# Two convolutions with batch norms: eight more nested chunks, and eight chunks measured on ScalarE

### What does this kernel compute?

```python
def _quant_ste(x, bits):
    n = float(2 ** (bits - 1) - 1)
    s = jnp.max(jnp.abs(x)) + 1e-12
    xq = jnp.round(x / s * n) / n * s
    return x + jax.lax.stop_gradient(xq - x)
...
identity = x
out = _qconv(x, w1)          # 3x3, 128 -> 128 channels, padding 1
out = _bn(out, gamma1, beta1)  # mean and variance over images and pixels
out = jax.nn.relu(out)
out = _qconv(out, w2)
out = _bn(out, gamma2, beta2)
out = out + identity
return jax.nn.relu(out)
```

### Which lines change?

The second chunk (c = 1) of the images 1, 5, 9, ..., 29 is nested as well, which makes 69 nested chunks. In the same eight images VectorE no longer measures the first chunk. ScalarE reads it twice instead, once for the sum and once for the sum of squares about a pivot, after its copies of the third and the fourth chunk; the passes write to places of `q` that nothing reads. In image 30 GpSimd turns the sums of the eight chunks into sets of count, mean and squares with five small operations, and VectorE aggregates them with four. Left out of the diff are the places of the new small buffers, the four new semaphores and a memset of weights.

```diff
@@ -39,9 +39,11 @@
 CN = CP * W
 CN2 = CP * W2
 
-NESTED = [(p, c) for p in range(1, B) for c in (0, 2) if (p, c) != (B - 1, 2)]
+ONE_BY_ACT = range(1, B - 1, 4)
+NESTED = [(p, c) for p in range(1, B) for c in (0, 1, 2) if (p, c) != (B - 1, 2) and (c != 1 or p in ONE_BY_ACT)]
 BY_ACT = (0, 1)
-COUNTED = B * CH - len(BY_ACT)
+COUNTED = B * CH - len(BY_ACT) - len(ONE_BY_ACT)
+COUNTED_HERE = ((B - 1) * CH - len(ONE_BY_ACT)) * HW // CH
 HALVES = ((0, 30), (30, H))
 FIRST = ((0, 16), (16, 30), (30, H))
 FIRST_PAIRS = ((0, 0, CP), (0, CP, 2 * CP), (1, 0, 2 * CP))
...
@@ -314,6 +323,10 @@
 
             return (p - 1) * CH + 2 * h + 2
 
+        def by_act_to(p):
+
+            return sum(n <= p for n in ONE_BY_ACT)
+
         def odd_free(f):
 
             p, c = NESTED[f - 2]
...
@@ -341,6 +354,8 @@
                 j = slot_b(p)
                 sp.wait_ge(stored[j], (p // SLOTS + 1) * 16)
                 sp.wait_ge(aggregated, p + 1)
+                if p in ONE_BY_ACT:
+                    sp.wait_ge(one_measured, 2 * by_act_to(p))
                 sp.dma_start(ring[:, j, :], x_d[:, image_at(p + SLOTS), :]).then_inc(x_loaded[j], 16)
 
             for p in range(B - SLOTS):
...
@@ -421,8 +436,20 @@
                     pool.wait_ge(q_ready, halves_before(p + 1)[0] + h + 1)
                     pool.wait_ge(shared_done, half_free(p + 1, h))
                     add_cols(p + 1, h, 0, PAIRS // 2 + 1)
-                    if (p + 1, c - 1) in NESTED:
-                        add_cols_odd(p + 1, c - 1)
+                    for quarter in (c - 1, c):
+                        if (p + 1, quarter) in NESTED:
+                            add_cols_odd(p + 1, quarter)
+                if (p, c) == (B - 2, 0):
+                    pool.wait_ge(one_measured, 2 * len(ONE_BY_ACT))
+                    nc.gpsimd.tensor_tensor(act_powers, act_sets[:, :, 1], act_sets[:, :, 1], ALU.mult).then_inc(powers_ready, 1)
+                    nc.gpsimd.memset(act_sets[:, :, 0:1], float(2 * CN)).then_inc(count_set, 1)
+                    pool.wait_ge(powers_ready, 1)
+                    nc.gpsimd.tensor_scalar(act_powers, act_powers, -1.0 / (2 * CN), None, ALU.mult).then_inc(powers_ready, 1)
+                    pool.wait_ge(pivot_ready, 1)
+                    nc.gpsimd.tensor_scalar(act_sets[:, :, 1], act_sets[:, :, 1], 1.0 / (2 * CN), triples[:, 0, 1:2],
+                                            ALU.mult, ALU.add).then_inc(act_sets_ready, 1)
+                    pool.wait_ge(powers_ready, 2)
+                    nc.gpsimd.tensor_tensor(act_sets[:, :, 2], act_powers, act_sets[:, :, 2], ALU.add).then_inc(act_sets_ready, 1)
             pool.wait_ge(measured, len(BY_ACT))
             for k in range(len(BY_ACT)):
                 own_set = last_sets[:, 3 * k:3 * k + 3]
...
@@ -588,6 +615,8 @@
                     act.wait_ge(x_loaded[slot_b(p)], 16 * loads_b(p))
                 if h == 0 and p >= 2:
                     act.wait_ge(own_done, (p - 1) * CH)
+                    if p - 2 in ONE_BY_ACT:
+                        act.wait_ge(one_measured, 2 * by_act_to(p - 2))
                 nc.scalar.activation(pixels(p, lo, hi), pixels_in(p, lo, hi), ACT.Identity,
                                      bias=v("raised"), scale=v("x_steps")).then_inc(q_ready, 1)
 
...
@@ -600,6 +629,20 @@
                 idle = q[:, (B - 2) % 2].rearrange("p h w -> p (h w)")[:, 2 * at * CN:2 * (at + 1) * CN]
                 return nc.scalar.activation(idle.rearrange("p (x n) -> p x n", x=4), sums_of_y1, (ACT.Identity, ACT.Square)[n],
                                             bias=v("minus_pivot"), accum_out=sums[:, at:at + 1])
+
+            def measure_one(p, n):
+
+                k = by_act_to(p) - 1
+                act.wait_ge(combined, p * CH + 1)
+                act.wait_ge(own_done, p * CH + 2)
+                act.wait_ge(pivot_ready, 1)
+                if 2 * k + n > 0:
+                    act.wait_ge(one_measured, 2 * k + n)
+                used_rows = q[:, p % 2, 1:PAIRS - 1, :].rearrange("p h (k c) -> p (h k) c", k=2)
+                unread = used_rows.rearrange("p (x j) c -> p x j c", x=4)[:, :, 0:2 * CP - 1:2, 0:W2]
+                nc.scalar.activation(unread, y1_chunk(p * CH).rearrange("p x (j c) -> p x j c", c=W2),
+                                     (ACT.Identity, ACT.Square)[n], bias=v("minus_pivot"),
+                                     accum_out=act_sets[:, k, 1 + n:2 + n]).then_inc(one_measured, 1)
 
             act.wait_ge(cleared, 2)
             act.wait_ge(rate_ready, 1)
...
@@ -620,6 +663,8 @@
                         quantize(1, 1)
                     elif p > 0 and c < 2 and p + 1 < B:
                         quantize(p + 1, c)
+                    elif p in ONE_BY_ACT:
+                        measure_one(p, c - 2)
                     elif p == B - 1 and c == 1:
                         act.wait_ge(own_done, (B - 1) * CH)
                         act.wait_ge(pivot_ready, 1)
...
@@ -795,16 +841,32 @@
             def aggregate_others():
 
                 dve.wait_ge(aggregated, B - 1)
-                nc.vector.memset(others[:, 0:1], float((B - 1) * HW))
+                nc.vector.memset(others[:, 0:1], float(COUNTED_HERE))
                 for k in range(len(BY_ACT)):
                     nc.vector.memset(last_sets[:, 3 * k:3 * k + 1], float(2 * CN))
                 link(nc.vector.bn_aggr(others[:, 1:3], triples[:, 0:B - 1, :].rearrange("p b s -> p (b s)")))
-                link_later(nc.vector.tensor_scalar(others[:, 2:3], others[:, 2:3], float((B - 1) * HW), None, ALU.mult))
+                link_later(nc.vector.tensor_scalar(others[:, 2:3], others[:, 2:3], float(COUNTED_HERE), None, ALU.mult))
+
+            def aggregate_by_act():
+
+                dve.wait_ge(aggregated, B - 2)
+                dve.wait_ge(act_sets_ready, 2)
+                dve.wait_ge(count_set, 1)
+                nc.vector.memset(others_by_act[:, 0:1], float(len(ONE_BY_ACT) * 2 * CN))
+                link_later(nc.vector.tensor_tensor(triples[:, 0:B - 2, 2], triples[:, 0:B - 2, 2], triples[:, 0:B - 2, 0],
+                                                   ALU.mult))
+                link(nc.vector.bn_aggr(others_by_act[:, 1:3], act_sets.rearrange("p b s -> p (b s)")))
+                link_later(nc.vector.tensor_scalar(others_by_act[:, 2:3], others_by_act[:, 2:3],
+                                                   float(len(ONE_BY_ACT) * 2 * CN), None, ALU.mult))
 
             def aggregate(p):
-                dve.wait_ge(counted, (p + 1) * CH)
+                dve.wait_ge(counted, (p + 1) * CH - by_act_to(p))
+                own_sets = stats[:, p % 2, 2:] if p in ONE_BY_ACT else stats[:, p % 2]
                 nc.vector.bn_aggr(triples[:, p, 1:3],
-                                  stats[:, p % 2].rearrange("p c s -> p (c s)")).then_inc(aggregated, 1)
+                                  own_sets.rearrange("p c s -> p (c s)")).then_inc(aggregated, 1)
+                if p == 0:
+                    dve.wait_ge(aggregated, 1)
+                    nc.vector.tensor_scalar(v("minus_pivot"), triples[:, 0, 1:2], -1.0, None, ALU.mult).then_inc(pivot_ready, 1)
 
             def scale2_of(mean, var):
 
...
@@ -831,19 +893,19 @@
                 combine(g)
                 if g >= B * CH - CH + len(BY_ACT):
                     count(g)
-                elif 0 < g <= B * CH - CH:
+                elif 0 < g <= B * CH - CH and not (c == 1 and p in ONE_BY_ACT):
                     count(g - 1)
                 if c == 1 and p > 0:
                     aggregate(p - 1)
                     if p == B - 1:
                         aggregate_others()
+                if (p, c) == (B - 2, 2):
+                    aggregate_by_act()
                 if c % 2 == 1 and p + 1 < B:
                     add_half(p + 1, c // 2)
 
                 if c == 0 and UNITS <= p < UNITS + 4:
                     dve.wait_ge(step, links[0])
-                    if p == UNITS:
-                        nc.vector.tensor_scalar(v("minus_pivot"), triples[:, 0, 1:2], -1.0, None, ALU.mult).then_inc(pivot_ready, 1)
                     link_later(unit_steps(0, v("gamma1_abs"), v("x_step"), 1.0)[p - UNITS]())
             dve.wait_ge(counted, COUNTED)
             dve.wait_ge(step, links[0])
```

More of the change, by code:

```diff
@@ L156, in build_program @@
         KEPT = used[0]
-        sets = small(2 * CH * 2 * 6 + B - TAILS + TAILS * TAIL)
+        sets = small(2 * CH * 2 * 6 + 6 + 3 * len(BY_ACT) + 4 * len(ONE_BY_ACT))
         stats = sets[:, 0:2 * CH * 2 * 6].rearrange("p (m c s) -> p m c s", m=2, s=6)
-        x_max = sets[:, 2 * CH * 2 * 6:]
-        others = sets[:, 2 * CH * 2 * 6:2 * CH * 2 * 6 + 3]
+        x_max = sets[:, 2 * CH * 2 * 6:2 * CH * 2 * 6 + B - TAILS + TAILS * TAIL]
+        others, others_by_act = (sets[:, 2 * CH * 2 * 6 + 3 * k:2 * CH * 2 * 6 + 3 * k + 3] for k in range(2))
         LAST = (CH + len(BY_ACT)) * 2 * 6 - 3 * len(BY_ACT)
-        last_sets = sets[:, LAST:2 * CH * 2 * 6 + 3]
```

(11 more changed lines are left out.)

### What does the profiler show before the change?

The page is one execution under the profiler, slowest core; times in us unless marked ns, Lnnn a source line. Parts: engine busy times, 40 slices in busy tenths (PEclk is TensorE's granted clock), DMA queues, the critical chain, the costliest instruction groups (busy, mean ns, idle before and its releaser), DMA issues.

```text
span 594.9 us, 10888 instructions; the slowest of 8 cores (590.3 to 594.9 us)
## 1 busy us (share of the span) xinstructions
PE 397.7 (67%) x4314; PEld 304.8 (51%) x4314; DVE 508.2 (85%) x836; ACT 277.3 (47%) x382; POOL 281.4 (47%) x268
## 2 busy tenths in 40 slices
PE   0000000000499999999999999999999987888810
PEld 0000000000258778878778878778888656655510
DVE  1199997767879999999999999999999976687584
ACT  0000000000036675766657566675756476676655
POOL 4000000000048999999999999999999600000000
PEclk9999999999999999999999999999999999899965
DMA  8999999999903999999999993000000289999998
GB/s 238 319 331 327 343 340 333 334 334 330 312 9 150 262 318 340 318 328 327 317 321 322 326 312 136 1 2 1 1 2 2 44 262 319 339 338 339 332 361 307
DMA packets 18482, 148.34 MB, mean 249 GB/s; under 512 B 2176, under 2 KB 3712, under 8 KB 8064
## 3 DMA queue, kind: packets, MB, share of 16 engines
q1 hardware_dynamic: 17568, 146.26, 74.6%
q10 hardware_dynamic: 864, 1.39, 0.9%
HBM read 113.92 MB, written 33.72 MB: 248 GB/s over the span
## 4 chain that ended last, share of the span: by engine, by line
PE 64%; DMA 21%; DVE 8%; issue 3%; ACT 2%; POOL 0%; another core or an unknown queue 0%; ACTq 0%; DVEq 0%
PE psum L524 22%; DMA ring<-x 16%; PE psum L476 15%; PE psum L558 12%; PE psum L474 8%; DMA ring<-gamma_rows 4%; PE psum L506 4%; DVE ring L711 3%; ACT ring L649 2%; PE psum L512 2%; PE psum L456 2%; DVE ring L748 1%; DVE taps_and_x L917 1%; DVE q L777 0%; DVE ring L785 0%
## 5 line engine op out<-in xcount | busy, mean ns | idle before, releaser
L415 POOL TENSOR_TENSOR ring<-ring 128x392 f32<-128x392 f32 (+1 forms) x128 | 183.5, 1434 | 28.3 <-ACT ring L618 24.9
L591 ACT ACTIVATE q<-ring,numbers 128x1680 uint16<-128x1680 f32 (+1 forms) x62 | 106.4, 1717 | 123.3 <-DVE numbers L754 123.3
L524 PE MATMUL psum<-q,taps_and_x 128*128 128x196 f16 x1512 | 153.6, 249 | 0.1
L396 POOL TENSOR_TENSOR ring<-q 128x420 f16<-128x420 f16 (+1 forms) x65 | 59.9, 921 | 164.1 <-DVE q L777 164.1
L524 PEld LDWEIGHTS psum<-q,taps_and_x 128*128 128x128 f16 x1512 | 132.9, 96 | 0.3 <-DVE by_image L785 0.3
L792 DVE BATCH_NORM_STATS2 ring<-ring 128x6 f32<-128x392 f32 x252 | 129.2, 552 | 0.1
L785 DVE CUSTOM_DVE_ANT_1 ring<-psum,ring 128x784 f32<-128x784 f32 x128 | 122.4, 956 | 2.6 <-POOL ring L415 2.5
L711 DVE TENSOR_REDUCE ring<-ring 128x1 f32<-128x3136 f32 x29 | 97.9, 3416 | 18.8 <-DMA ring<-x 18.8
L613 ACT COPY ring<-psum 128x392 f32<-128x392 f32 x128 | 62.2, 486 | 102.5 <-PE psum L476 99.2
L456 PE MATMUL psum<-w_t 128*128 128x384 f16 x92 | 19.2, 353 | 113.7 <-DVE ring L748 113.2
L476 PE MATMUL psum<-u,taps_and_x 128*128 128x392 f16 x256 | 85.3, 333 | 0.2 <-DVE u L766 0.2
(11 more groups left out here) (105 smaller groups left out, 309.8 us busy)
## 6 DMA issues: line engine op xcount, KB each, us to landing
ring<-x SPq DMA_DIRECT2D x46, 1568.0 KB, 37.0
y_spill<-ring SPq DMA_DIRECT2D x17, 1568.0 KB, 14.7
ring<-y_spill SPq DMA_DIRECT2D x15, 1568.0 KB, 24.2
ring<-x SPq DMA_DIRECT2D x12, 392.0 KB, 25.3
ring<-x_own SPq DMA_DIRECT2D x3, 1568.0 KB, 37.8
out<-ring SPq DMA_DIRECT2D x12, 392.0 KB, 5.2
ring<-y_spill SPq DMA_DIRECT2D x2, 784.0 KB, 8.5
ring<-w ACTq DMA_DIRECT2D x2, 576.0 KB, 21.4
```

The source lines that it names most:

```text
L415: nc.gpsimd.tensor_tensor(here[:, 0:2 * rows].rearrange("p (r k) n -> p r k n", k=2), here[:, 2:4].rearrange("p (r k) n -> p r k n", r=1). ...
L524: mm = pe.matmul(bank, w1_t[:, ODD_ROW * row + 5 * k + weight, :], rows(c, row + 2 * k)[:, :, AT_COL[at_col]:AT_COL[at_col] + W2], start=( ...
L591: nc.scalar.activation(pixels(p, lo, hi), pixels_in(p, lo, hi), ACT.Identity, bias=v("raised"), scale=v("x_steps")).then_inc(q_ready, 1)
```

### How long did it take before?

| | |
|---|---|
| time, median of 3 | 592.34 us (592.3 to 592.82) |
| profiled execution, its own time | 596.64 us |
| span of its slowest core | 594.9 us |
| busy over the span | PE 397.7 us (67%), DVE 508.2 (85%), ACT 277.3 (47%), POOL 281.4 (47%) |
| busy within 200 to 240 us | PE 40.00, DVE 40.00, ACT 27.33, POOL 36.65 |
| L415, sum on GpSimd | 1.86 us with two rows, 1.05 with one |
| L613 and L618, copies on ScalarE | 0.49 us, and 0.49 (nested) or 0.34 |
| L792, `bn_stats` on VectorE | 0.55 us each, two for a chunk |
| L591, L640, passes on ScalarE over half an image | 1.6 to 1.8 us |
| tiny operations on GpSimd (L430, L431, L434) | 0.20 to 0.27 us each |

### What did the forecast say?

TensorE was taken to bound the kernel where the change acts. A net loss of 2.2 us over eight images plus about 0.5 us for bookkeeping gave +2.7 us; the forecast was 594.8 us, range 591.0 to 597.5.

### Faster or slower?

The edit cost 0.97% of the run time.

The kernel after takes 598.82 us against 592.5 us before: a ratio of 1.0097, with a 95% interval of 1.0082 to 1.0112. It is slower by about 6 us, where 2.5 us were forecast. One of the five executions after took 621.92 us, and one each of the first two experiments 633.95 and 639.07 us: cores 4 to 7 were granted a lower clock in them (0.85 to 0.96, where the others had 0.98), and the ratios leave them out.

The account below looks back on a forecast made before the run.

Parts of the forecast that it names:

- TensorE bounds the stage and gains 0.17 us in each of eight chunks: First convolution: TensorE runs matmuls without a gap; nested chunks take 2.27 us instead of 2.44, freeing 1.4 us in all.
- ScalarE has room for the passes, and VectorE's relief is worth nothing by itself: ScalarE's waits in third and fourth chunks hold most of two passes; VectorE's 8 fewer chunk measurements alone gain nothing.
- A lag of GpSimd makes TensorE wait behind each of the eight images: Next image's first chunk: third chunk's sum starts 1.2 us later, delays the combination, and TensorE stalls about 0.45 us.
- GpSimd has only some 0.7 us of idle time in an image: GpSimd, per image of 9.42 us: only some 0.7 us idle to take the longer sum and earlier column sum.
- The bookkeeping costs 0.5 us: Image 30: GpSimd's five small operations, some 0.2 to 0.3 us each, fall into its lag and cost about 0.5 us.

Follow-up runs that it names:

- the first two experiments: Kernel before with only the eight second chunks nested, 596.87 us; kernel after without that nesting, keeping ScalarE's passes and the bookkeeping, 593.89 us.

### Why was the prediction wrong, and what the cause is?

**The main cause.** The eight new nested chunks save TensorE 0.17 us each, 1.4 us in all. But in each of them GpSimd's sum has two rows instead of one and takes 1.89 us instead of 1.03, and it starts 0.16 us later, since ScalarE's copy before it takes 0.51 us instead of 0.34. From there to its sum of the third chunk GpSimd has no idle time, so that sum starts 1.02 us later in its image. VectorE's combination waits for the sum, and the next image's own matmuls wait for the combination, 0.67 us in seven of the eight images. With GpSimd's sum of these chunks left at one row, its second column sum cut to one pair row, and nothing else changed, the first convolution took 302.5 us instead of 308.5; before the change it took 302.4. So the new work of GpSimd costs 6.0 us, and without it the rest of the change comes out even: 1.4 us gained, about 1.5 lost to bookkeeping.

The second column sum, 0.58 us, has no part in the 1.02 us. It is made one image earlier, and what it delays is made up by then: in the trace of the kernel after, GpSimd stands idle for 0.26 us or more just ahead of the second chunk's sum in each of the eight images. Whether it costs anything in another way no run shows, as none cut it out alone.

**What the forecast had, and what the first convolution shows.** The forecast was too low because two of its terms were too small and one was missing:

| term | forecast, us | measured, us |
|---|---|---|
| TensorE's gain in eight chunks | -1.4 | -1.4 |
| its waits, one at each of the eight images | 8 times 0.45, +3.6 | +5.2 |
| bookkeeping in images 30 and 31 | +0.5 | +1.7 |
| the wait in image 6 | 0 | +0.6 |
| sum | +2.7 | +6.1 |

(The 594.8 us that were forecast are 0.2 less than this sum gives, 592.34 + 2.7 = 595.0.)

**TensorE bounds the stage and gains 0.17 us in each of eight chunks: right.** A nested chunk took 2.27 us and an unnested one 2.44 before, and the newly nested ones took 2.27.

**ScalarE has room for the passes, and VectorE's relief is worth nothing by itself: right.** With the passes and without the new nesting, every image up to image 29 kept its 9.42 us. The relief even did a little harm once the nesting was there. With the nesting alone, and VectorE measuring everything, TensorE waited about 0.55 us at each of the eight images, for the row addition; with the relief it waited 0.67 us, for the combination.

**A lag of GpSimd makes TensorE wait behind each of the eight images: right in kind, too small.** This is the step that failed first. The prediction put the wait at 0.45 us and it was 0.67. Its start of the third chunk's sum was close: 1.2 us later was forecast and 1.02 measured. Most of the difference is that the second chunk's sum starts 0.16 us later instead of 0.3, as ScalarE's copy before it begins when it did before and only takes longer. But the third chunk's sum was priced at its usual 1.85 us, and in seven of the eight images it took 2.19. The reason is VectorE's row addition: relieved of the first chunk's measurement, VectorE starts it 0.07 us ahead of the sum, and it holds the sum up. With that addition cut to one of its 14 pair rows, the sum took 1.85 us again, the combination started 0.34 us earlier against the sum's start, the wait was 0.33 us, and the stage took 305.9 to 306.1 us instead of 308.5. Of these 2.6 us, 2.4 are the seven collisions; the other 0.2 lie in image 1, where the sum is first and the shorter addition itself counts. With the sum's start earlier than forecast and its duration longer, the combination ended 10.69 us behind the start of its image instead of 10.57; that TensorE started 0.07 us behind that end, which was priced at nothing, makes up most of the rest.

**GpSimd has only some 0.7 us of idle time in an image: right, and even that was partly in use.** Before, in image 17, it is 0.78 us. In the two longer stretches of it, 0.41 and 0.25 us, VectorE finishes its two row additions, 0.44 us behind the end of GpSimd's sum each time. The timeline of before shows the second: the sum runs from 336.91 to 338.76, and the addition, which takes 0.54 us where nothing is in its way, took 0.83:

```profile
338.38 0.83 DVE L766 TENSOR_TENSOR u<-q 128x812 f16<-128x812 f16 x1
```

So part of the 240.00 us of 240 for which VectorE looks busy before (from 200 to 440 us) was waiting within the addition.

**The bookkeeping costs 0.5 us: wrong, it was 1.35 us alone and 1.7 us in the kernel after.** GpSimd's five small operations were priced about right, 0.10 to 0.54 us each and 1.36 us together. With the passes and the bookkeeping alone they make VectorE's combination of image 30's third chunk 0.74 us late (9.33 us behind the start of the image instead of 8.59). What was left out is VectorE's side, 0.50 us more: its four operations stand ahead of the next combination, and the second chunk of image 31 waits for that one. The last 0.1 us come with the next row addition. The timeline of the kernel after (L831 is the combination):

```profile
464.87 0.19 DVE L856 TENSOR_TENSOR by_image<-by_image 128x30 f32<-128x30 f32 x1
464.89 0.06 DVE L855 MEMSET ring<- 128x1 f32 x1
464.98 0.25 DVE L858 BATCH_NORM_AGGREGATE ring<-ring 128x2 f32<-128x24 f32 x1
465.26 0.15 DVE L859 TENSOR_SCALAR ring<-ring 128x1 f32<-128x1 f32 x1
465.38 0.97 DVE L831 CUSTOM_DVE_ANT_1 ring<-psum,ring 128x784 f32<-128x784 f32 x1
```

They hold the combination back by 0.51 us (464.87 to 465.38), and that second chunk took 3.01 us instead of 2.45. With the passes alone and no new nesting it took 3.02 us, so this part belongs to the bookkeeping and not to the nesting. The kernel after loses 0.4 us more here, as the new nested chunk of image 29 has made GpSimd and VectorE late already.

**Image 6: not foreseen, 0.6 us.** VectorE makes a tiny operation there, of one column, which took 0.14 us in the kernel before. It starts 0.04 us behind GpSimd's column sum and ends when that ends:

```profile
229.80 0.56 DVE L807 TENSOR_TENSOR numbers<-numbers 128x1 f32<-128x1 f32 x1
...
232.33 1.32 DVE L812 TENSOR_TENSOR u<-q 128x812 f16<-128x812 f16 x1
...
233.76 0.33 PE L503 MATMUL psum<-u,taps_and_x 128*128 128x392 f16 x1 [0.45 <-issue]
```

```profile
229.76 0.58 POOL L419 TENSOR_TENSOR ring<-q 128x224 f16<-128x224 f16 x1
```

The row addition behind it starts 0.12 us behind the start of GpSimd's next sum, ends 0.43 us behind that sum's end, and the shared matmuls of image 7 start 0.11 us after it. In images 10, 14, 18, 22 and 26, which follow new nested chunks as image 6 does but have no such operation, the addition starts 0.5 us earlier in the image, and nothing waits. With GpSimd's new work cut short the tiny operation still takes 0.54 us, and the wait is gone: it takes GpSimd's lag as well. No run took the tiny operation out, so its part is read from the order of the operations and not shown by an experiment.

The range, 591.0 to 597.5 us, ended 1.3 us below the measured 598.82: every sum had one price, and the bookkeeping only half of its parts. What would have shown the first in the trace of before is the row addition's own duration: 0.83 us in one half of the image and 1.13 in the other, for the same shape.

### What carries over to other kernels?

When a fast engine's work is traded for a slower one's, look at the slower engine within the chunk where the work lands, and at what stands behind it in its queue; its mean idle time says little, and may be the time in which another engine does work that cannot overlap. If the same operation in the same shape has two durations in a trace, find out what ends the longer one before you take either as a price. Relieving an engine also moves the start of its next operation, and that can put it ahead of work that matters more.

### What did the runs show of the hardware?

VectorE's addition of two SBUF tensors and GpSimd's sum, also of SBUF tensors, hold each other up: the one that is first delays the other. With the addition first, by 0.07 us, GpSimd's sum took 2.19 us instead of 1.86; that is 0.33 us more, where 0.47 us of the addition's recorded time were left. With the sum first, VectorE's addition ended 0.44 us behind the sum's end in nearly every image of the kernel after, and its recorded duration was 0.56 to 1.47 us (2.15 in image 1), in step with how early it had started; with the way clear it was 0.54. The Trainium skill says this too, on its page "SBUF — State Buffer", section "Who interferes with whom": a VectorE instruction with two SBUF inputs contends with a GpSimd instruction that reads SBUF, and whichever came first keeps the other out. The trace agrees, and so does the run with the shortened addition, in which the sum took 1.85 us again. VectorE's combination, which has one input in PSUM, ran alongside GpSimd's sums at 0.95 to 0.97 us throughout.

What had not been expected is that an operation of one column is held up as well: it took 0.56 us, where GpSimd's column sum had 0.54 us to run, and 0.14 us in the kernel before.

The first convolution repeats within 0.02 us over the eight cores of the kernel before, while their whole spans differ by 4.6 us (590.3 to 594.9). A change in one stage is read far better from that stage in the trace than from the kernel's time.
